# Cross-attention with the context folded into Wq and Wo, in a decoder layer

**Profiler page.** How to read it: one execution, slowest core, us unless ns; L and a number is a source line. 1 busy time by engine, 2 the same in 40 slices (tenths; PEclk the granted TensorE clock), 3 DMA queues, 4 the chain that set the end, 5 groups by cost and what they waited for, 6 DMA issues and landing times. The chain is left out here.

```text
span 2839.7 us, 59139 instructions
## 1 busy us (share of the span) xinstructions
PE 2633.7 (93%) x18775; PEld 1742.1 (61%) x18836; DVE 2213.0 (78%) x4641; ACT 1725.4 (61%) x2330; POOL 927.2 (33%) x1153
## 2 busy tenths in 40 slices
PE   3999999999999999999999999938999999999974
PEld 1665666566566566566566566527667667666642
DVE  7886887887887787788688688644888878878875
ACT  6664665565566466466466466452777767767753
POOL 1221211221222222122122122102566656656654
PEclk7999999999999999999999999959999999999997
DMA  7000100100100100100100010070000000000000
GB/s 247 23 30 27 50 22 27 50 22 30 53 23 30 46 23 22 61 23 22 54 23 29 27 35 22 34 281 15 13 24 24 16 24 24 16 24 24 16 12 15
DMA packets 47540, 112.45 MB, mean 40 GB/s; under 512 B 5344, under 2 KB 5984, under 8 KB 46432
## 3 DMA queue, kind: packets, MB, share of 16 engines
q1 hardware_dynamic: 47328, 109.65, 11.3%
HBM read 92.60 MB, written 17.04 MB: 39 GB/s over the span
## 5 line engine op out<-in xcount | busy, mean ns | idle before, releaser
L722 DVE SCALAR_TENSOR_TENSOR m_xbc<-m_raw,m_cw,m_xbc 128x512 f32<-128x512 f32 x960 | 704.6, 748 | 125.3 <-ACT m_xbc L565 71.6
L152 PE MATMUL m_pj<-m_xhi,m_whi 128*128 128x512 f16 x1280 | 488.2, 381 | 16.4 <-DVE m_wlo L701 15.4
L152 PE MATMUL m_pj<-m_xlo,m_whi 128*128 128x512 f16 x1280 | 487.7, 381 | 0.0
L152 PE MATMUL m_pj<-m_xhi,m_wlo 128*128 128x512 f16 x1280 | 487.6, 381 | 0.0
L564 ACT ACTIVATE m_raw<-m_pj 128x512 f32<-128x512 f32 x320 | 191.3, 598 | 272.2 <-PE m_pj L152 271.7
L281 POOL COPY m_tails<-m_raw 128x3 f32 (+1 forms) x320 | 125.1, 391 | 634.2 <-ACT m_xbc L565 628.5
L571 ACT ACTIVATE m_xbc<-m_xbc 128x512 f32<-128x512 f32 x320 | 202.1, 632 | 177.4 <-DVE m_xbc L722 176.8
L565 ACT ACTIVATE m_xbc<-m_pj,m_cb,m_cw 128x512 f32<-128x512 f32 x320 | 247.9, 775 | 0.0
L152 PEld LDWEIGHTS m_pj<-m_xhi,m_whi 128*128 (+1 forms) x1280 | 132.1, 103 | 142.7 <-DVE m_wlo L701 15.8
L152 PEld LDWEIGHTS m_pj<-m_xhi,m_wlo 128*128 (+1 forms) x1280 | 125.8, 98 | 153.0 <-issue 3.3
L152 PEld LDWEIGHTS m_pj<-m_xlo,m_whi 128*128 (+1 forms) x1280 | 125.9, 98 | 125.8 <-issue 2.8
(11 more groups left out here) (266 smaller groups left out, 6320.5 us busy)
## 6 DMA issues: line engine op xcount, KB each, us to landing
m_cumB<-cums SPq DMA_DIRECT2D x64, 512.0 KB, 3.7
m_xin<-in_x SPq DMA_DIRECT2D x8, 1024.0 KB, 6.2
m_decG<-in_x SPq DMA_DIRECT2D x8, 1024.0 KB, 5.4
a_big<-x SPq DMA_DIRECT2D x32, 256.0 KB, 2.7
out<-a_ob SPq DMA_DIRECT2D x32, 256.0 KB, 2.0
m_ybuf<-in_winT SPq DMA_DIRECT2D x6, 1024.0 KB, 5.5
m_xbc<-in_winT SPq DMA_DIRECT2D x6, 1024.0 KB, 5.8
a_big<-in_w1T SPq DMA_DIRECT2D x2, 2048.0 KB, 20.1
```

What stands on the lines that cost most here:

```text
L152: mm = eng.matmul(out, a(k), b(k), start=(k == 0 and a is (xhi_ if swap else whi_) and b is (whi_ if swap else xhi_)), stop=(k == n - 1 an ...
L722: dve.scalar_tensor_tensor(out=acc, in0=raw[slot][:, k:k + T], scalar=cw[:, bass.ds(ch, 1), k], in1=acc, op0=ALU.mult, op1=ALU.add).then_i ...
```

**Old kernel.**

- median of 3 runs: 2837.64 us (2835.95 to 2839.03)
- the profiled execution's span (and own time): 2839.7 us
- PE busy: 2633.7 us (93%)
- DVE busy: 2213.0 us (78%)
- ACT busy: 1725.4 us (61%)
- POOL busy: 927.2 us (33%)

**Task.**

```python
qh, kh, vh = heads(q @ Wq), heads(kv @ Wk), heads(kv @ Wv)
attn = softmax(einsum('bhnd,bhmd->bhnm', qh, kh) * 64 ** -0.5)
xattn = merge(einsum('bhnm,bhmd->bhnd', attn, vh)) @ Wo + bo
...
h = bitlinear(layernorm(x, ln1_g, ln1_b), w1, b1)     # rows quantised, weights to -1, 0, 1
h = layernorm(gelu(h), ln2_g, ln2_b)                  # 2048 wide
h = bitlinear(h, w2, b2)
...
x = _layernorm(x + mamba(x)); x = _layernorm(x + xattn(x, ctx)); x = _layernorm(x + ffn(x))
```

**Modification.** The context is the same for all rows of a sequence, so its products with the weights are made once, in the setup, for each sequence: M = Wq K^T (512 x 1232, all heads side by side) and V' = V Wo (1232 rows padded to 1280, x 512), with bo in an extra row that meets a column of ones in the probabilities. Both are kept as two f16 parts. A chunk then computes its scores as x M and its attention output as probabilities times V', three products of f16 parts each; the probabilities are transposed in ten tiles of 128 columns and split into two parts. The Q projection, its eviction, the separate V matmul and the sum with bo are gone from the loop.

The LayerNorm ahead of the FFN takes its statistics from those of the one before it (a second column of `vr`, `rs`), two steps of its affine part are scalar_tensor_tensor, and two elementwise steps move to ScalarE. GpSimd's multiplication by g2 and addition of n2 (2048 columns) are two instructions of 1024 each. All five lists are in another order, a chunk is spread over up to ten turns (`LAST` 6 to 9), and all turns are written out. W2 is staged in the buffers of W1, once W1 is rounded.

```diff
-LAST = 6
+LAST = 9
+SLOTS = 8
+HEADS_OF = ((0, 6), (6, 6), (12, 4))
+PROBS = ((0, 4, 0), (4, 4, 1), (8, 2, 0))
...
# SyncE: W2 into the staging buffers of W1
-            sp.wait_ge(S["lo_cut"], 2)
-            for i in range(2):
-                sp.dma_start(staged_w2[i]...
+            for i in range(2):
+                sp.wait_ge(S["wdone"], i + 1)
+                sp.dma_start(staged[i]...
...
# GpSimd
+                    for hf in range(2):
+                        part = slice(hf * DF // 2, (hf + 1) * DF // 2)
+                        ins = pool.tensor_tensor(h1[:, c % 2, part], h1[:, c % 2, part], g2[:, part], ALU.mult)
+                    ins.then_inc(S["g2_mul"], 1)
...
# TensorE, setup
+            for k in range(KD):
+                for g, (j0, nj) in enumerate(GROUPS):
...
+                    for j in range(nj):
+                        for s in range(2):
+                            mm = pe.matmul(dst[s][:, j * B * M_CTX:(j + 1) * B * M_CTX], wqT[s * HD:(s + 1) * HD, j0 + j, k * P:(k + 1) * P],
+                                           KT[s * HD:(s + 1) * HD, j0 + j].rearrange("p b m -> p (b m)"), start=True, stop=True)
+                    mm.then_inc(S["unit_full"], 2)
...
+                for t in range(NT):
...
+                        mm = pe.matmul(dst[:, :], VS[:, b, at:at + P], wo[:, j, :], start=(j == mine[0]), stop=(j == mine[-1] and t < NT - 1))
...
# TensorE, a turn
-                        mm = pe.matmul(bank[j // PER_BANK][:, o:o + PW], qT[:, j, :], KB[:, b, j, :], start=True, stop=True)
...
-                                mm = pe.matmul(bank[3 + gr][s * HD:(s + 1) * HD, j * P:(j + 1) * P], V[0:M_CTX, b, h * HD:(h + 1) * HD],
-                                               PT[0:M_CTX, h, :], start=True, stop=True)
...
-                            mm = split_matmul(pe, bank[gr][:, i * P:(i + 1) * P],
-                                              lambda k: wqhi[:, k, j * P:(j + 1) * P], lambda k: wqlo[:, k, j * P:(j + 1) * P],
-                                              lambda k: xhi[:, k, :], lambda k: xlo[:, k, :], KD)
...
-                    split_matmul(pe, bank[7][:, :], lambda k: ohi[:, k, :], lambda k: olo[:, k, :],
-                                 lambda k: wohi[:, k, :], lambda k: wolo[:, k, :], KI).then_inc(S["wo_full"], 1)
+                    split_matmul(pe, bank[7][:, :], lambda t: pthi[:, t, :], lambda t: ptlo[:, t, :],
+                                 lambda t: vhi[:, seq(c), t, :], lambda t: vlo[:, seq(c), t, :], NT).then_inc(S["wo_full"], 1)
...
+                    for h0, nh in HEADS_OF:
+                        cols = slice(h0 * M_CTX, (h0 + nh) * M_CTX)
+                        mm = split_matmul(pe, bank[h0 // 6][:, 0:nh * M_CTX], lambda k: xhi[:, k, :], lambda k: xlo[:, k, :],
+                                          lambda k: mhi[:, k, seq(c), cols], lambda k: mlo[:, k, seq(c), cols], KD)
...
# ScalarE and VectorE, setup: the high and the low part of each piece of M and V'
+            for v in range(M_UNITS):
+                fused_hi(v)
+            magnitudes(0, w1_cols, "w1_in")
+            for v in range(M_UNITS, M_UNITS + NT + 4):
+                fused_hi(v)
+            ternary(0, w1_cols)
+            for v in range(M_UNITS + NT + 4, M_UNITS + V_UNITS):
+                fused_hi(v)
+            magnitudes(1, w2_cols, "w2_in")
+            ternary(1, w2_cols)
...
+            for v in range(M_UNITS + NT):
+                fused_lo(v)
+            rounded(0)
+            for v in range(M_UNITS + NT, M_UNITS + V_UNITS):
+                fused_lo(v)
+            rounded(1)
...
# VectorE, a turn: the FFN's first LayerNorm from the statistics of the one before
+                    dve.tensor_scalar(vr["c"][:, 1:2], mv["c"][:, 1:2], 1 + EPS, EPS * EPS, ALU.mult, ALU.add).then_inc(S["c_chain"], 1)
...
+                    dve.scalar_tensor_tensor(out=hx, in0=x[:, c % SLOTS, :], scalar=mv["c"][:, 0:1], in1=g1[:, :], op0=ALU.subtract, op1=ALU.mult).then_inc(S["c_chain"], 1)
...
+                    dve.scalar_tensor_tensor(out=hx, in0=hx, scalar=rs["c"][:, 1:2], in1=n1[:, :], op0=ALU.mult, op1=ALU.add).then_inc(S["hx_chain"], 1)
```

More of the change, by code:

```diff
@@ L1006 @@
 KF = DF // P
-PW = 2 * M_CTX
-PER_BANK = 3
+CW = H * M_CTX
+NT = -(-CW // P)
+PRW = NT * P
+ONE = CW
+GROUPS = ((0, 3), (3, 3), (6, 2))
 SCALE = HD ** -0.5
+CSCALE = 64.0
+PSCALE = 256.0
 MAGIC = 1.5 * 2.0 ** 23
@@ L1012, with strip_starts @@
 CLIP = 1e-5
-LAST = 6
+LAST = 9
+SLOTS = 8
+HEADS_OF = ((0, 6), (6, 6), (12, 4))
+PROBS = ((0, 4, 0), (4, 4, 1), (8, 2, 0))
+def strip_starts():
+    starts = [0]
+    for j in range(1, PAIRS):
+        edge = j * 2 * M_CTX
+        left = edge % P
+        starts.append(starts[-1] + 2 * M_CTX + max(left, P - left))
+    return starts
+STRIP = strip_starts()
+STRIPS = STRIP[-1] + 2 * M_CTX + P
 def attention_ffn(nc, x1_d, ctxT_d, wq_d, wk_d, wv_d, wo_d, bo_d, g1_d, n1_d, w1T_d, b1_d, g2_d, n2_d, w2T_d, b2_d, out_d, B, NB):
@@ L1022, in attention_ffn @@
     NCH = B * NB * NC
+    PER_SEQ = NB * NC
     ctx = ExitStack()
@@ L1038, in attention_ffn @@
-        V = sb("V", [P, B, DI])
-        big = sb("big", [P, 16800])
+        big = sb("big", [P, 16384])
         half_w = KD * DF // 2
[L1041 to L1045, removed]
@@ new lines, in attention_ffn @@
+        wo = big[:, 4096:8192].rearrange("p (j n) -> p j n", j=PAIRS)
+        staged = [big[:, 2 * half_w + i * half_w:2 * half_w + (i + 1) * half_w] for i in range(2)]
+        x = big[:, 0:4096].rearrange("p (c n) -> p c n", c=SLOTS)
+        h1 = big[:, 4096:8192].rearrange("p (c n) -> p c n", c=2)
+        pr = big[:, 8192:10752].rearrange("p (c n) -> p c n", c=2)
+        hx = big[:, 10752:11264]
+        ob = big[:, 11264:11776]
+        pthi = big[:, 11776:12416].bitcast(F16).rearrange("p (k t) -> p k t", k=NT)
@@ L1057, in attention_ffn @@
         wv = wkv[:, 2048:4096].rearrange("p (k n) -> p k n", k=KC)
[L1058 to L1067, removed]
+        g1, n1, b2 = (sb(n, [P, DM]) for n in ("g1", "n1", "b2"))
+        rows = sb("rows", [P, 3, DF])
+        b1, g2, n2 = (rows[:, n, :] for n in range(3))
+        ctxT = g1[:, 0:KC * B * M_CTX].rearrange("p (b k m) -> p b k m", k=KC, b=B)
+        KT = b1[:, 0:PAIRS * B * M_CTX].rearrange("p (j b m) -> p j b m", j=PAIRS, b=B)
+        bo_row = b1[0:1, 1280:1280 + DM]
+        one_hot = b1[0:1, 1800:1800 + P]
+        VS = rows[:, 1:3, 0:STRIPS]
         ident = sb("ident", [P, P])
@@ L1095, in split_matmul, with pairs_of, fused_of, kv_puts @@
             return mm
[L1097 to L1118, removed]
+        def pairs_of(t):
+            return [j for j in range(PAIRS) if j * 2 * M_CTX < (t + 1) * P and (j + 1) * 2 * M_CTX > t * P]
+        def fused_of(unit, dst):
+            k, rest = divmod(unit, len(GROUPS) * 2)
+            g, s = divmod(rest, 2)
+            j0, nj = GROUPS[g]
+            return dst[:, k, :, :].rearrange("p b (j s m) -> p j s b m", j=PAIRS, s=2)[:, j0:j0 + nj, s]
+        def kv_puts(unit):
+            return unit + 1 if unit < len(GROUPS) else len(GROUPS) + sum(V_PUTS[:unit - len(GROUPS) + 1])
         block = ctx.enter_context(nc.Block())
@@ L1137, in _ @@
+            for dst, src in ((b1, b1_d), (g2, g2_d), (n2, n2_d)):
                 sp.dma_start(dst[:, :], src.partition_broadcast(P)).then_inc(S["rows_in"], 16)
[L1138 to L1158, removed]
@@ L1160, in _, with load @@
-            turns(sp, turn)
-            for s in range(2):
-                sp.wait_ge(S[f"stored{s}"], 16 * NCH // 2)
+            def load(ch):
+                if ch >= 2:
+                    sp.wait_ge(S["xT"], ch - 1)
+                if ch >= SLOTS:
+                    sp.wait_ge(S["f_chain"], (ch - SLOTS) * 5 + 1)
+                sp.dma_start(x[:, ch % SLOTS, :], x1_d[ch * P:(ch + 1) * P, :]).then_inc(S[f"x_in{ch % 2}"], 16)
+            load(0)
+            for m in range(NCH + LAST):
+                if m + 1 < NCH:
+                    load(m + 1)
+                c = m - 7
+                if live(c):
+                    sp.wait_ge(S["f_chain"], c * 5 + 5)
+                    sp.dma_start(out_d[c * P:(c + 1) * P, :], ob).then_inc(S["stored"], 16)
@@ L1165, in _ @@
+            sp.wait_ge(S["stored"], 16 * NCH)
         @block.gpsimd
@@ new lines, in opened @@
+            def opened(u):
+                if u >= TURNED:
+                    v = u - TURNED
+                    if v < KV_UNITS:
+                        pe.wait_ge(S["kv_put"], kv_puts(v))
+                    elif v < M_FIRST:
+                        pe.wait_ge(S["q_turned"], v - KV_UNITS + 1)
+                    else:
+                        pe.wait_ge(S["fused_lo"], v - M_FIRST + 1)
+                return bank[u % TURNED]
+            for w, (wt, got) in enumerate(((wk, "wk_in"), (wv, "wv_in"))):
+                pe.wait_ge(S[got], 16)
+                for g, (j0, nj) in enumerate(GROUPS):
+                    dst = opened(w * len(GROUPS) + g)
```

(243 more changed lines are left out.)

757 lines of the change are left out of this document (372 added, 385 removed).

**Effect.** Faster: a run takes 3.5% less time than it did.

The changed kernel takes 2739.68 us (median of 4 runs, 2736.98 to 2740.56), the kernel before 2838.34: a ratio of 0.965, 95% interval 0.9636 to 0.9663. It is 98.7 us faster; the forecast was 2815 us.

A forecast was written before the change was run, and what follows sets the result against it. TensorE was taken to set the pace, busy 196 of 200 us. 64 us saved less 40 of setup and 10 of filling and draining gave 14, a little more with fewer waits: 2815 us, 8 in 10 between 2770 and 2862.

The forecast's parts named there:

- a sum of 14 us saved and a little more: Whole kernel: 64 us saved in the turns, less 40 for setup and 10 for filling and draining; more if waits are fewer.
- TensorE's list: Attention work per chunk of 128 rows: 17.1 us before, 14.6 after, 2.5 us less on a chunk of roughly 26 us.
- With a little lost to waits: Steady turns: TensorE stays the limit and some gain goes to waits, leaving 2.0 us x 32 = 64 us saved.
- The fear in the prediction: Steady turns: VectorE's in-order list takes the pace at 25.5 us a chunk, ending at 2865 us; slower had chance 0.28.
- where the prediction estimated 20.5: VectorE's list for a chunk: shrinks from about 21.6 us to an estimated 20.5, so TensorE should stay the limit.
- The setup, +40 us: Before the first chunk: folding M and V' and W2's load waiting for W1's rounding start it 40 us later.
- Filling and draining, +10 us: Both ends of the chunk pipeline: more stages lengthen filling and draining by some 10 us.

**Why the prediction was wrong.**

The kernel became 98.7 us faster (2838.34 to 2739.68 us), and the forecast was 2815 us, within 2770 to 2862: a sum of 14 us saved and a little more. The direction and the engine were right, the size was not.

**The main cause.** An even turn (one chunk of 128 rows) went from 25.85 to 22.33 us. The saving over 32 of them is 113 us, and 28 us of setup are paid back out of that. It took two things together. TensorE's list of work became shorter, and the other engines' lists were changed so that TensorE never waits. Neither alone gives it. With the old order and a list of TensorE shorter by 3.6 us, the turn only fell to 24.90 us and the kernel took 2808.6 us, because VectorE's list, 21.5 us of work and 3.4 us of waits for ScalarE and GpSimd, took over. With the new order and 3.59 us put back on TensorE's list, the turn was 25.92 us, longer by just that, and the kernel took 2852.0 us, 12 us slower than the kernel before. There the turn follows TensorE's work, so the old list of 25.0 us of work would have turned in some 25.0 us in the new order; that is an estimate, and was not run.

**TensorE's list: right.** The prediction had 17.1 us of attention work replaced by 14.6, 2.5 us saved. By the distances of starts in the two timelines the old parts were 16.5 us (Q projection 96 x 55.8 ns, scores 2.3, transposes 1.8, V 1.9, Wo 5.2), the new ones 13.8 (scores 6.25, V' 6.47, transposes 1.1): 2.7 us saved. Both sides were put too high by much the same, so the difference is closer than either side. The prediction took the rate of 512-column matmuls from 128-column ones, 55.9 ns x 4 = 224 ns, and the trace has 216. The Trainium skill ("TensorE: Matmul & The Clock Gate", section "Back-to-back issue gap") gives the distance of two isolated matmuls as the columns over 2.4 GHz plus 2.5 ns, so four narrow ones carry that addition four times; the trace agrees, with 55.8 and 216 ns. The 81 and 131 ns that the same section has for streams with weight loads between them differ from this trace, whose streams have such loads; the measurement decides.

**"With a little lost to waits": this is the step that failed.** From the 2.5 us the prediction took off 0.5 for new waits and counted 2.0. It put what the change could win back of the old waits at nothing. The turn lost 3.52 us instead. The old turn of 25.85 us held only about 25.0 us of TensorE's work (16.5 of attention, 8.5 of FFN and transposes by the starts); the other 0.8 were two short waits for VectorE, 0.4 us in the records, and the gaps around them. The busy share of 98% shows 0.5 of these 0.8 us. In the new turn there are none. The 0.8 won back and the 0.5 not lost are 1.3 us a turn, 42 us of the 87 that the sum missed (101 us less span against 14); the rest is the setup, the ends, the loop and 0.2 us a turn of TensorE's list. The fear in the prediction, that VectorE's list takes the pace with its waits, was real, but for the old order: there it stood at 24.90 us, one microsecond behind TensorE. In the new order it stands closer still. With 4.24 us taken off TensorE's list, the turns in which the clock held were 22.27 us, against 22.33 in the changed kernel. That VectorE does not set the pace there is a matter of less than 0.1 us, and its list of 19.55 us, where the prediction estimated 20.5, has its part in that.

**Which part of the new lists does it.** With VectorE's list lengthened by three repeated steps to 20.9 us, almost its old length of 21.5, the new order turned in 23.05 us. So of the 3.52 us, 0.95 were to be had with the old lists (the 24.90 us), 0.72 come with VectorE's shorter list (19.55 us), and the 1.85 between them with the new order, of which the 0.6 us by which the lengthened list still fell short of the old one may take a part. No run parted the order from the steps that were dropped, joined or moved to ScalarE, so how much of this is the order itself stays open. VectorE's waits were 2.0 us a turn there and 3.4 in the old order: the waits for GpSimd's powers and for ScalarE's high halves are gone from its list. GpSimd's halves of 1024 columns have no part in it: with whole rows the kernel took 2736.7 us at the same turn.

**The setup, +40 us: too much, but of the right kind.** The prediction put the first chunk 40 us later, and it starts 28.4 us later. As foreseen, W2 is loaded and rounded after W1, its last piece from 1938.1 us instead of 1907.5.

**Filling and draining, +10 us: wrong sign.** More stages were to lengthen both ends. Against 32 even turns each, the changed kernel spends about 6 us less there, although its work is spread over up to ten turns: turns that hold only part of the work are short (the first seven take 138.2 us, and took 145.9 before).

**Not seen at all: the loop.** The old loop's two jumps back and its end made turns of up to 30.8 us. Writing that loop out, with the old order, took the kernel from 2839.9 to 2831.0 us and made the 24 turns behind the filling even. The changed kernel's turns are written out and even as well; what the old long turns had above 25.85 us adds up to 11.0 us.

Together, in us of the spans: -112.6 for the turns, +28.4 for the setup, -6.1 for the ends, -11.0 for the loop, and but for rounding -101.4 in all.

**What to carry to other kernels.**

When the pacing engine's list is to be shortened, look at the one that stands next: its busy time plus its waits for engines other than the pacing one tells how far the turn can fall. Here VectorE's were 21.4 us of work and 3.8 us of waits in the kernel before, 25.2 together, and the turn with the shorter TensorE list stopped at 24.90 us: 0.95 of 3.6 us were had until the lists were changed. A busy share of 98% does not say how little an engine waits; add up its work by the distances of the starts and compare with the turn (25.0 of 25.85 us here). And once a TensorE list without a pause is cut further, look at the granted clock: cutting it by 4.24 us here made most turns 1.55 us longer, and gained 0.06 us where the clock held.

**What the runs showed of the hardware.**

Less work for TensorE made the kernel slower. With 4.24 us taken off its list it waited 1.7, 0.8, 0.4 and 0.3 us in a turn, and the granted clock went from 1.00 to 0.50 for some 3 us of most turns; these were 23.88 us long. In two turns of the same execution, with the same waits, the clock stayed at the upper level and the turn was 22.27 us. In the old order with a shortened list, waits of 1.3, 1.2, 0.3 and 0.2 us in a turn went with a clock of 1.00. The loop's two jumps back and its end, on all engines, cost some 10 us, while 24 turns more of written-out instructions cost no more than 0.06 us a turn (25.91 against 25.85 us).
